# Scaling by 1/S taken from the scan's gradient to the left operands of PE's products

**Trace summary.** How to read it: one execution, slowest core, us unless ns; L and a number is a source line. 1 busy time by engine, 2 the same in 40 slices (tenths; PEclk the granted TensorE clock), 3 DMA queues, 4 the chain that set the end, 5 groups by cost and what they waited for, 6 DMA issues and landing times. The chain is left out here.

```text
span 3308.3 us, 125892 instructions
## 1 busy us (share of the span) xinstructions
PE 2216.3 (67%) x49112; PEld 1590.9 (48%) x49112; DVE 2739.7 (83%) x10608; ACT 1333.5 (40%) x4829; POOL 1111.6 (34%) x1329
## 2 busy tenths in 40 slices
PE   0000000377767669998999899998989999746689
PEld 0000000244444456666666666666666666523379
DVE  8799999798888967777777777777777777689976
ACT  0300200145555434444444444444444444433455
POOL 0000000078888733333333333333333333244400
PEclk9555555699999955555555555555555555567789
DMA  4000000133333322222222222222222222233212
GB/s 161 0 0 0 0 0 0 54 123 134 133 130 130 132 54 45 43 44 42 44 45 43 42 44 45 43 45 42 44 43 44 43 43 44 59 106 110 68 62 100
DMA packets 379967, 197.06 MB, mean 60 GB/s; under 512 B 260016, under 2 KB 349368, under 8 KB 378296
## 3 DMA queue, kind: packets, MB, share of 16 engines
q1 hardware_dynamic: 369400, 189.38, 20.0%
q10 hardware_dynamic: 10048, 0.43, 0.2%
HBM read 98.14 MB, written 91.52 MB: 57 GB/s over the span
## 5 line engine op out<-in xcount | busy, mean ns | idle before, releaser
L1007 POOL TENSOR_TENSOR scan_pairs<-scan_raw_sb,scan_pair_mask 128x128 f32<-128x128 f32 x392 | 173.1, 463 | 1095.8 <-ACT scan_raw_sb L1046 1095.8
L1069 ACT ACTIVATE scan_sc_root<-scan_st 128x1 f32<-128x1 f32 x784 | 158.9, 203 | 670.6 <-DVE scan_st L1269 666.4
L1142 PE MATMUL scan_z_ps<-scan_grad,scan_pairs 32*32 32x32 f32 x6264 | 269.2, 246 | 139.0 <-DVE scan_grad L1288 136.3
L999 POOL TENSOR_SCALAR scan_kq_blocks<-scan_kq_compact,constants 128x256 f32<-128x256 f32 x392 | 356.4, 924 | 9.4 <-DMA scan_kq_compact<-dram_kq_features 9.2
L728 PE MATMUL ps_qk<-constants,proj_w_nat 128*128 128x128 f32 x8 | 2.2, 435 | 510.0 <-DMA proj_b_row<-in_ttt_b_dram 510.0
L1148 PE MATMUL scan_w_ps<-scan_grad,scan_k_rows 32*64 32x32 f32 x6264 | 341.9, 300 | 0.0
L1288 DVE SCALAR_TENSOR_TENSOR scan_grad<-scan_sc_zc,scan_sc_e,scan_sc_mq 128x32 f32<-128x32 f32 x784 | 212.1, 271 | 146.7 <-ACT scan_sc_mq L1075 145.8
L424 DVE SCALAR_TENSOR_TENSOR pool<-pool,limits 128x12768 f32<-128x12768 f32 (+2 forms) x24 | 322.1, 13422 | 12.5 <-ACT pool L409 11.7
L1142 PEld LDWEIGHTS scan_z_ps<-scan_grad,scan_pairs 32*32 32x32 f32 x6264 | 165.3, 136 | 296.3 <-DVE scan_grad L1288 293.4
L1130 PE MATMUL scan_z_ps<-scan_w_state,scan_kq_blocks 64*32 64x32 f32 x6272 | 253.0, 244 | 26.6 <-ACT scan_w_state L1058 12.4
L1075 ACT ACTIVATE scan_sc_mq<-scan_sc_m,scan_sc_rq 128x32 f32<-128x32 f32 x784 | 252.1, 322 | 33.5 <-DVE scan_sc_m L1279 11.8
(11 more groups left out here) (283 smaller groups left out, 5697.3 us busy)
## 6 DMA issues: line engine op xcount, KB each, us to landing
dram_scan_rows<-proj_row SPq DMA_DIRECT2D x98, 272.0 KB, 2.1
scan_rows<-dram_scan_rows SPq DMA_DIRECT2D x784, 34.0 KB, 2.0
dram_kq_features<-proj_kqT SPq DMA_DIRECT2D x98, 256.0 KB, 2.1
scan_kq_compact<-dram_kq_features SPq DMA_DIRECT2D x196, 128.0 KB, 2.3
image<-in_x_dram SPq DMA_DIRECT2D x8, 1568.0 KB, 19.6
dram_q_tokens<-proj_qk_rotated SPq DMA_DIRECT2D x98, 128.0 KB, 1.7
dram_scan_outputs<-scan_zbar SPq DMA_DIRECT2D x784, 16.0 KB, 1.6
fin_z<-dram_scan_outputs SPq DMA_DIRECT2D x14, 896.0 KB, 4.9
```

The source lines that it names most:

```text
L999: nc.gpsimd.tensor_scalar(kqE[:, p, :, :, j // 2, j % 2, :], kqc[:, j // 2, :, p * CH:(p + 1) * CH, :], k.chan_head[:, j % 2:j % 2 + 1], N ...
L1142: last = nc.tensor.matmul(out[rows_of(r)], pairs[rows_of(r)], grads[rows_of(r)], start=False, stop=True)
```

**Old kernel.**

| what | value |
|---|---|
| median of 3 runs | 3311.73 us |
| profiled execution: its own time, span | 3310.1 us, 3308.3 us |
| DVE busy | 2739.7 us, 83% |
| PE busy (matmuls) | 2216.3 us, 67% |
| ACT busy | 1333.5 us, 40% |
| POOL busy | 1111.6 us, 34% |

**Task.**

```python
def _ln_l2_bwd(Z, tgt, g, b):
    D = Z.shape[-1]
    mu = Z.mean(-1, keepdims=True)
    var = ((Z - mu) ** 2).mean(-1, keepdims=True)
    std = jnp.sqrt(var + EPS_IN)
    xh = (Z - mu) / std
    gxh = (g * xh + b - tgt) * g
    return (D * gxh - gxh.sum(-1, keepdims=True) - xh * (gxh * xh).sum(-1, keepdims=True)) / (D * std)
...
def step(carry, inp):
    W1c, b1c = carry
    xq, xk, xv, et = inp
    Z1 = xk @ W1c + b1c
    grad = _ln_l2_bwd(Z1, xv - xk, g, bb)
    Attn1 = jnp.tril(xq @ xk.swapaxes(-1, -2))
    b1_bar = b1c - jnp.tril(et) @ grad
    Z1_bar = xq @ W1c - et * Attn1 @ grad + b1_bar
    last_eta = et[..., -1, :, None]
    W1n = W1c - (last_eta * xk).swapaxes(-1, -2) @ grad
    b1n = b1c - (last_eta * grad).sum(-2, keepdims=True)
    return ((W1n, b1n), xq + _ln(Z1_bar, g, bb, EPS_IN))
```

**Patch.** The gradient is no longer divided by S: `grad` is now e times `zc` less `m`, where it was e times `zc` less `m` times `rq`, and the sum e is scaled by `rq` instead of its square. ACT instead multiplies the chunk's left operands, the pair matrices and the key rows, which now lie side by side in one tile (128 elements a partition), by `rq` into a scaled copy with two buffers. A second ACT instruction scales the rate (128x1) of the running sum. PE waits for the scaled copy beside the gradient. ACT's square and its product `mq` are gone.

```diff
@@ -909,15 +910,16 @@
         kq_rows = sb("kq_compact", [P, 3 * PAST])
         kqc = kq_rows[:, 0:4 * RING].rearrange("p (a g m t) -> p a g m t", a=2, g=2, t=CS)
         kqE = sb("kq_blocks", [P, 2, 2, CH, 2, 2, CS])
-        kblk = sb("k_rows", [P, 2, CH, 2, HD])
         g2l = sb("g2_lr", [P, 2, CH, HD])
         raw_sb = sb("raw_sb", [P, 2, HALF, PW])
-        pair = sb("pairs", [P, 2, CH, 2, PW])
+        lhs = sb("lhs", [P, 2, CH, 2 * PW + 2 * HD])
+        pair, kblk = lhs[:, :, :, 0:2 * PW], lhs[:, :, :, 2 * PW:]
+        lhs_s = sb("lhs_scaled", [P, 2, 2 * PW + 2 * HD])
         zb = sb("zbar", [P, 2, CH, HD])
         st = sb("st", [P, 6])
-        y, yc, zc, m, mq, junk = (sb("sc_" + n, [P, HD]) for n in ("y", "yc", "zc", "m", "mq", "junk"))
+        y, yc, zc, m, junk = (sb("sc_" + n, [P, HD]) for n in ("y", "yc", "zc", "m", "junk"))
         grad = sb("grad", [P, 2, HD])
-        ysum, root, rq, r4, e = (sb("sc_" + n, [P, 1]) for n in ("ysum", "root", "rq", "r4", "e"))
+        ysum, root, rq, rate_s, e = (sb("sc_" + n, [P, 1]) for n in ("ysum", "root", "rq", "rate", "e"))
 
         z_ps, zb_ps = ([pb(f"{n}_ps{i}") for i in range(2)] for n in ("z", "zbar"))
         w_ps = pb("w_ps", 2)
@@ -932,8 +934,8 @@
         z_ready, grad_ready, w_updated, w_copied = (sem(n) for n in ("z_ready", "grad_ready", "w_updated", "w_copied"))
         sum_ready, mean_ready = sem("grad_sum_ready"), sem("grad_sum_mean_ready")
         zbar_done, zb_ready = sem("zbar_done"), sem("zb_ready")
-        stat_done, y_done, rq_ready, yc_done, zc_done, root_ready, m_ready, r4_ready, mq_ready, e_done = (
-            sem("scan_" + n) for n in ("stat", "y", "rq", "yc", "zc", "root", "m", "r4", "mq", "e"))
+        stat_done, y_done, rq_ready, yc_done, zc_done, root_ready, m_ready, lhs_ready, rate_ready, zbar_added, e_done = (
+            sem("scan_" + n) for n in ("stat", "y", "rq", "yc", "zc", "root", "m", "lhs", "rate", "zbar_added", "e"))
 
         def load_rows(sp, T, p):
             ins = k.row_dram[bass.ds(T, 1)].rearrange("o (n t) (h r) -> h (o t) n r", n=CH, r=ROW)
@@ -1002,7 +1004,7 @@
                 def masked(T, p, half):
                     pool.wait_ge(raw_ready, 2 * T + half + 1)
                     for s in range(2):
-                        out = pair[:, p, half * HALF:(half + 1) * HALF, s, :]
+                        out = pair[:, p, half * HALF:(half + 1) * HALF, s * PW:(s + 1) * PW]
                         raw = raw_sb[:, half, :, s * CS:(s + 1) * CS]
                         last = nc.gpsimd.tensor_tensor(
                             out.rearrange("p n (h i) -> p n h i", i=CS),
@@ -1033,7 +1035,7 @@
                 def key_rows(T, p, h):
                     if h == 0:
                         act.wait_ge(rows_loaded[p], rows_in(T))
-                    nc.scalar.activation(kblk[:, p, :, h, :], rows[:, p, :, 0:HD], ACT.Copy,
+                    nc.scalar.activation(kblk[:, p, :, h * HD:(h + 1) * HD], rows[:, p, :, 0:HD], ACT.Copy,
                                          scale=khead[:, h:h + 1]).then_inc(kblk_ready, 1)
 
                 def raw_out(T, half):
@@ -1067,12 +1069,17 @@
                         c = T * CH + n
                         act.wait_ge(stat_done, c + 1)
                         nc.scalar.activation(root[:], st[:, 2:3], ACT.Sqrt).then_inc(root_ready, 1)
-                        act.wait_ge(rq_ready, c + 1)
-                        nc.scalar.activation(r4[:], rq[:], ACT.Square).then_inc(r4_ready, 1)
                         if c > 0:
                             state_out(c)
-                        act.wait_ge(m_ready, c + 1)
-                        nc.scalar.activation(mq[:], m[:], ACT.Copy, scale=rq[:]).then_inc(mq_ready, 1)
+                        if n == 0:
+                            act.wait_ge(kblk_ready, (T + 1) * 2)
+                        if n % HALF == 0:
+                            act.wait_ge(pair_ready, 2 * T + n // HALF + 1)
+                        act.wait_ge(rq_ready, c + 1)
+                        if c > 1:
+                            act.wait_ge(zbar_added, c - 1)
+                        nc.scalar.activation(lhs_s[:, n % 2, :], lhs[:, p, n, :], ACT.Copy, scale=rq[:]).then_inc(lhs_ready, 1)
+                        nc.scalar.activation(rate_s[:], last_rate[:], ACT.Copy, scale=rq[:]).then_inc(rate_ready, 1)
                         if n == 0:
                             raw_out(T, 1)
                         if n == 2 and T > 0:
@@ -1146,14 +1153,15 @@
                     for r in range(PAIRS):
                         half = slice(64 * (r % 2), 64 * (r % 2) + 64)
                         last = nc.tensor.matmul(w_ps[half, r // 2 * 512:r // 2 * 512 + HD],
-                                                kblk[rows_of(r), p, n, :, :].rearrange("p h d -> p (h d)"),
+                                                lhs_s[rows_of(r), n % 2, 2 * PW:],
                                                 grad[rows_of(r), n % 2, :], start=False, stop=True, skip_group_check=True)
                     return last
 
                 def through_zbar(p, n):
                     for r in range(PAIRS):
-                        nc.tensor.matmul(zbar(n)[rows_of(r)], pair[rows_of(r), p, n, 1, :], grad[rows_of(r), n % 2, :],
-                                         start=False, stop=False, skip_group_check=True)
+                        last = nc.tensor.matmul(zbar(n)[rows_of(r)], lhs_s[rows_of(r), n % 2, PW:2 * PW], grad[rows_of(r), n % 2, :],
+                                                start=False, stop=False, skip_group_check=True)
+                    last.then_inc(zbar_added, 1)
 
                 def zbar(n):
                     return zb_ps[n // HALF][:, (n % HALF) * HD:(n % HALF + 1) * HD]
@@ -1188,16 +1196,14 @@
                         end = c == TILES * CH - 1
                         if not end:
                             pe.wait_ge(grad_ready, c + 1)
-                            if n % HALF == 0:
-                                pe.wait_ge(pair_ready, 2 * T + n // HALF + 1)
-                            through_z(z_of(n + 1), pair[:, p, n, 0, :], grad[:, n % 2, :]).then_inc(z_ready, 1)
-                            if n == 0:
-                                pe.wait_ge(kblk_ready, (T + 1) * 2)
+                            pe.wait_ge(lhs_ready, c + 1)
+                            through_z(z_of(n + 1), lhs_s[:, n % 2, 0:PW], grad[:, n % 2, :]).then_inc(z_ready, 1)
                             state_update(p, n).then_inc(w_updated, 1)
                         if n % HALF == 0 and (T > 0 or n > 0):
                             pe.wait_ge(zb_ready, 2 * T if n else 2 * T - 1) if 2 * T > 0 else None
                         else:
                             pe.wait_ge(grad_ready, c + 1)
+                            pe.wait_ge(lhs_ready, c + 1)
                             pe.wait_ge(w_copied, c + 1)
                         queries_base(p, n, n % 2)
                         through_zbar(p, n)
@@ -1279,21 +1285,20 @@
                         nc.vector.scalar_tensor_tensor(out=m[:], in0=u, scalar=root[:], in1=yc[:],
                                                        op0=ALU.mult, op1=ALU.add).then_inc(m_ready, 1)
                         dve.wait_ge(m_ready, c + 1)
-                        dve.wait_ge(r4_ready, c + 1)
-                        nc.vector.tensor_tensor_reduce(out=junk[:], in0=z, in1=m[:], scale=r4[:], scalar=0.0,
+                        nc.vector.tensor_tensor_reduce(out=junk[:], in0=z, in1=m[:], scale=rq[:], scalar=0.0,
                                                        op0=ALU.mult, op1=ALU.add, accum_out=e[:]).then_inc(e_done, 1)
                         dve.wait_ge(e_done, c + 1)
                         dve.wait_ge(zc_done, c + 1)
-                        dve.wait_ge(mq_ready, c + 1)
-                        nc.vector.scalar_tensor_tensor(out=grad[:, n % 2, :], in0=zc[:], scalar=e[:], in1=mq[:],
+                        nc.vector.scalar_tensor_tensor(out=grad[:, n % 2, :], in0=zc[:], scalar=e[:], in1=m[:],
                                                        op0=ALU.mult, op1=ALU.subtract).then_inc(grad_ready, 1)
                         if not (T == TILES - 1 and n == CH - 1):
                             dve.wait_ge(grad_ready, c + 1)
+                            dve.wait_ge(rate_ready, c + 1)
                             even = n == 0 and p == 0 and T > 0
                             if even:
                                 dve.wait_ge(mean_ready, T // 2)
                             nc.vector.scalar_tensor_tensor(out=gsum[:, (n + 1) % CH, :], in0=grad[:, n % 2, :],
-                                                           scalar=last_rate[:], in1=gmean[:] if even else gsum[:, n, :],
+                                                           scalar=rate_s[:], in1=gmean[:] if even else gsum[:, n, :],
                                                            op0=ALU.mult, op1=ALU.add).then_inc(sum_ready, 1)
 
```

**After the run.** Faster: a run takes 2.2% less time than it did.

The kernel after takes 3236.65 us (median of 4 runs, 3236.11 to 3237.44) against 3311.26 us before in the same comparison. The ratio is 0.9776, with a 95% interval of 0.9764 to 0.9789: 74.6 us less, 2.2%.

What follows compares the result with a forecast made beforehand. A loop through DVE, PE and ACT was taken to bound the scan; 0.13 us in chunks with room and 0.05 us in others, about 0.096 us over 784 chunks, take 75 us off: 3236 us, range 3210 to 3268 us.

Steps and rivals of the forecast that it cites:

- The cause: In the scan's loop the gradient waits last for ACT's product of m and 1/S: 0.185 us a chunk, 128.0 us over 693.
- The gain of a chunk with room: In four or five of a tile's eight chunks PE lets the whole 0.13 us through.
- The hand-over from the accumulator: Part of the wait before the gradient that stays after the change: about 0.05 us a chunk.
- The new operand: ACT's scaling of 128 elements a partition: estimated 0.40 us, ending at 2003.87, before the gradient's new end of about 2004.16.
- The scaled rate: ACT's scaled rate for the running sum: 0.2 us behind the scaled operand, in time.
- PE's full chunks: Chunks with the next tile's products or the sums for the outputs: 0.05 us counted in each.
- The strongest way to the other side: Scaled operand comes last in two chunks of a tile: 49 us added, no gain, 3360 us; chance of slower 0.04.

**Why the time came out as forecast.**

The forecast was 3236 us and the kernel takes 3236.65 us. The cause was right; that the number was right to within 1 us is luck, as three terms of the sum were off and their errors cancelled. The forecast counted four or five of eight chunks at 0.13 us and the others at 0.05 us, 0.096 us on average; measured were 0.093 us, very differently spread. Below, chunk 0 is the first of an even tile, and 15 the last of the odd tile behind it.

- **The cause was named rightly.** The gradient waited last for ACT's product of m and 1/S. Its idle time fell from 0.185 to 0.037 us a chunk. This is the main cause: a kernel that kept all of ACT's instructions and lost only this wait, as the gradient used the product of the chunk before which makes its outputs false, took 3250.1 us against 3310.9 us, 61 us of the 75 us.
- **The gain of a chunk with room was put too low, at 0.13 us.** Measured are 0.17 us (chunk 5: 2.069 us to 1.903 us). The hand-over from the accumulator took 0.037 us where 0.05 us was forecast. The larger part is a wait that the forecast gave no price: the change also took away DVE's wait for ACT's square ahead of the sum e, and the idle time there fell from 0.058 to 0.036 us. The square ended only 0.05 to 0.09 us before DVE's own m in three chunks of four, and the sum never started sooner than 0.14 us after the square's end, so this wait ended last there. Where the square ended 0.13 us or more before m, the wait cost nothing. The kernel after with the square put back ahead of the state copy took 3240.5 us, and with DVE's wait for it as well 3249.1 us. So the steps from 3310.9 us are 61 us for the gradient's wait (3250.1 us), 9 us for the wait for the square and 4 us for the square itself ahead of the state copy, 74 us in all.
- **The new operand is off the path, as forecast.** ACT's scaling of 128 elements takes 0.402 us where 0.40 us was estimated, and ended 0.33 us before the gradient did in a chunk with room, and 0.50 us on average. Making it later by putting a square ahead of it moved the end by those 4 us, state copy included. The scaled rate took 0.28 us and not 0.2 us; it was still in time.
- **PE's full chunks were said to let 0.05 us through; they let 0.000 to 0.014 us through.** Chunks 1, 6, 7, 14 and 15 stay at 2.15 to 2.17 us. In chunk 6 PE is still streaming the bias sums for the outputs when the gradient is ready, so DVE starts on z 0.90 us after the gradient's start, where it was 0.78 us in the kernel before. In chunk 1 DVE also waits, ahead of its running sum, for a mean that PE sums and ACT copies: 0.49 us now, 0.30 us before. The forecast didn't name this wait.
- **GpSimd was left out of the sum.** Chunks 2, 3, 9 and 11 gained only 0.04 to 0.06 us. There GpSimd writes the next tile's key and query blocks, and DVE's instructions beside it stretch. They did so before the change too, but more after it: on average m of chunk 2 went from 0.41 to 0.51 us, the gradient of chunk 2 from 0.39 to 0.46 us and that of chunk 10 from 0.26 to 0.45 us. The gradient of chunk 9 got shorter, from 0.40 to 0.27 us, and chunk 10, whose time begins with it, gained 0.30 us. In one chunk 2 of the kernel after, m and then the gradient stretch, while e does not (timeline):

```profile
2009.68 3.62 POOL L1001 TENSOR_SCALAR scan_kq_blocks<-scan_kq_compact,constants 128x256 f32<-128x256 f32 x4
...
2011.46 0.52 DVE L1285 SCALAR_TENSOR_TENSOR scan_sc_m<-scan_rows,scan_sc_root,scan_sc_yc 128x32 f32<-128x32 f32 x1
...
2012.02 0.25 DVE L1288 CUSTOM_DVE_ANT_0 scan_sc_junk<-scan_z_ps,scan_sc_m,scan_sc_rq 128x32 f32<-128x32 f32 x1
...
2012.32 0.57 DVE L1292 SCALAR_TENSOR_TENSOR scan_grad<-scan_sc_zc,scan_sc_e,scan_sc_m 128x32 f32<-128x32 f32 x1
```

  The Trainium skill, page "SBUF — State Buffer", section "Who interferes with whom", says that a DVE instruction with two inputs in SBUF contends with a GpSimd instruction that reads SBUF, and one with at most one such input, outside DVE's two-port modes, doesn't. The trace agrees: m and the gradient read two tiles in SBUF and take 0.52 and 0.57 us instead of 0.25 us, while e, whose z lies in PSUM, keeps 0.25 us.
- **Together.** A chunk with room wins 0.166 us (chunks 0, 5, 8 and 13), which over 784 chunks would be 130 us; 75 us came out. With the products and bias sums for the outputs left out on PE, and most of GpSimd's key and query blocks too, the same change was worth 110.8 us (3268.4 to 3157.6 us): 36 us of the missing part were kept by those two engines' work. About 16 us of them are PE's, by an estimate from chunks 6 and 14, where no DVE instruction was stretched; no run measured the shares apart. What is still missing lies for the most part in chunks 7 and 15, where GpSimd's mask products stayed, and in chunk 1, which still waited for its mean and gained 0.05 us.
- **The strongest way to the other side**, the scaled operand coming last and a time of 3360 us, didn't come near. ACT's scaling of the next key rows follows the scaled operand and the rate in chunks 3 and 4, and the chunks behind them, 4 and 5, took 1.94 and 1.90 us, no longer than others with room by more than 0.03 us.

**What to carry to other kernels.**

When a loop runs through several engines, look at what the last instruction waits for, and move its scale factor to an operand that is ready early. Price such a change chunk by chunk and not by the mean: here six chunks in sixteen gained 0.13 to 0.17 us and five gained next to nothing, because another engine's work ended last there. Go through every wait in front of an instruction on the path as well, and take the time from the end of what it waits for to the start of the instruction: ACT's square ended before DVE's m each time, and in most chunks DVE's wait for it still ended last.

**What the chip showed that was not expected.**

- DVE's sum e started 0.036 us after DVE's own m had ended, but never sooner than 0.14 us after the end of ACT's square, when it waited for that as well. So a square that ended 0.05 to 0.09 us before m still held e up, by 0.02 us a chunk on average and 8.7 us over the kernel. A second wait by itself cost nothing: with the square done 0.13 us or more before m the idle time was 0.036 us as with one wait, and ahead of the running sum it was 0.036 us with one wait (23.3 us over 650) and 0.037 us with two (25.1 us over 679).
- ACT's scaling of a 128x1 tile by 1/S took 0.280 us behind the larger scaling; the square of the same size, with nothing scaled, took 0.203 us.
- The granted TensorE clock differs without moving the time. The profiled execution of the kernel before had a mean of 0.626, that of after 0.712. The difference lies in the early stages, where PE has next to nothing to do. Stretches of the span of before and of after (length, busy us and instructions of PE, PEld, DVE, ACT and POOL, granted clock, DMA share, GB/s):

```profile
0.00:500.00 500.00, 9.09 (x38) 7.52 (x38) 463.09 (x213) 51.66 (x21) 4.34 (x17) 0.59 0.08 27
...
1300.00:1700.00 400.00, 360.92 (x10800) 262.90 (x10800) 315.47 (x2032) 194.08 (x889) 137.68 (x207) 0.50 0.21 43
```

```profile
0.00:500.00 500.00, 9.65 (x38) 7.98 (x38) 462.46 (x213) 51.66 (x21) 4.32 (x17) 1.00 0.08 27
...
1300.00:1700.00 400.00, 371.98 (x11323) 281.90 (x11320) 332.32 (x2132) 203.31 (x933) 144.37 (x218) 0.50 0.22 45
```

  In the scan it is 0.50, the lower of the two levels (1.2 of 2.4 GHz), in both. One run of the kernel after had a mean of 0.629 and took 3237.4 us; the three at 0.712 took 3236.1 to 3236.7 us.
